# Two buffers for the high and low parts of x, values in two halves, and an own load for w_o

**Profile.** How to read it: one execution, slowest core, us unless ns; L and a number is a source line. 1 busy time by engine, 2 the same in 40 slices (tenths; PEclk the granted TensorE clock), 3 DMA queues, 4 the chain that set the end, 5 groups by cost and what they waited for, 6 DMA issues and landing times. The chain is left out here.

```text
span 2288.7 us, 80547 instructions
## 1 busy us (share of the span) xinstructions
PE 1855.4 (81%) x32778; PEld 1405.4 (61%) x32778; DVE 1675.8 (73%) x3371; ACT 1233.5 (54%) x2229; POOL 1325.2 (58%) x2356
## 2 busy tenths in 40 slices
PE   2257777479898888888888888888889888888986
PEld 1114455357676676767676766776667766766774
DVE  4455656477888878788778787878887788877774
ACT  1203455345666656565556665666665566655663
POOL 0000000386777777777677777767776777776770
PEclk9657888699999999999999999999999999999998
DMA  1001000132222232222322223222222222232220
GB/s 29 10 0 28 15 14 0 48 83 70 54 59 61 54 98 58 59 63 56 88 59 55 56 61 92 57 56 54 64 72 76 58 54 61 56 76 51 61 56 25
DMA packets 121210, 122.70 MB, mean 54 GB/s; under 512 B 54342, under 2 KB 70932, under 8 KB 120852
## 3 DMA queue, kind: packets, MB, share of 16 engines
q1 hardware_dynamic: 120852, 117.67, 20.6%
HBM read 22.14 MB, written 1.05 MB: 10 GB/s over the span
## 5 line engine op out<-in xcount | busy, mean ns | idle before, releaser
L378 POOL TENSOR_TENSOR rotated<-times_cos,times_sin 128x512 f32<-128x512 f32 x384 | 490.2, 1282 | 279.3 <-DVE times_sin L814 278.3
L459 ACT ACTIVATE squares<-bank 128x512 f32<-128x512 f32 x384 | 229.7, 598 | 422.5 <-PE bank L606 408.6
L386 POOL TENSOR_TENSOR rotated<-rotated,inv_norm 128x512 f32<-128x512 f32 x384 | 391.2, 1051 | 3.9
L604 PE MATMUL bank<-w_hi,xs_hi 128*128 128x512 f32 x576 | 294.6, 512 | 94.4 <-DVE xs_lo L800 72.4
L811 DVE TENSOR_TENSOR times_cos<-bank,rotary_tables 128x512 f32<-128x512 f32 x384 | 261.5, 681 | 115.0 <-ACT squares L459 88.2
L814 DVE TENSOR_TENSOR times_sin<-bank,rotary_tables 128x512 f32<-128x512 f32 x384 | 261.4, 681 | 0.0
L816 DVE TENSOR_REDUCE sum_squares<-squares 128x8 f32<-128x512 f32 x384 | 259.5, 676 | 0.0
L657 PE MATMUL bank<-v_windows,probT 64*32 64x64 f32 x12288 | 167.9, 225 | 94.5 <-issue 93.6
L344 POOL MEMSET three_halves<- 128x32 f32 x1 | 0.1, 125 | 421.2 <-POOLq L1271 421.2
L615 PE MATMUL bank<-ident,rotated 128*128 128x128 f32 x1536 | 234.8, 276 | 5.4 <-ACT qT L477 1.1
L605 PE MATMUL bank<-w_lo,xs_hi 128*128 128x512 f32 x576 | 231.2, 401 | 0.0
(11 more groups left out here) (235 smaller groups left out, 3808.8 us busy)
## 6 DMA issues: line engine op xcount, KB each, us to landing
v_windows<-v_tokens SPq DMA_DIRECT2D x1440, 64.0 KB
w_stage<-in_Wqkv_dram SPq DMA_DIRECT2D x36, 256.0 KB, 3.6
w_o<-in_Wo_dram SPq DMA_DIRECT2D x6, 512.0 KB
ctx_tok<-in_ctx_dram SPq DMA_DIRECT2D x8, 256.0 KB, 2.8
w<-in_W_dram SPq DMA_DIRECT2D x6, 341.0 KB
x_tok<-in_x_dram SPq DMA_DIRECT2D x8, 128.0 KB, 2.7
mask_rows<-in_mask_dram SPq DMA_DIRECT2D x8, 128.0 KB, 3.0
out_dram<-y_tok SPq DMA_DIRECT2D x8, 128.0 KB, 1.8
```

Of the source, the lines that this page charges most:

```text
L378: nc.gpsimd.tensor_tensor(U[:, f // 4, f % 4, :], tc[:, f % 2, :], ts[:, f % 2, :], ALU.add).then_inc(added.sem, 1)
L386: nc.gpsimd.tensor_tensor(v, v, r, ALU.mult).then_inc(scaled.sem, 1)
L604: nc.tensor.matmul(out, xh[:, tok], wh[:, c, :], start=True, stop=False)
```

**Timings so far.**

| what | before |
| --- | --- |
| time, median of 3 runs | 2280.86 us (2270.29 to 2283.53) |
| the profiled execution's own time | 2290.49 us |
| its span | 2288.7 us |
| granted TensorE clock, mean over the span | 0.945 |
| PE (TensorE matmuls) busy | 1855.4 us, 81% |
| DVE (VectorE) busy | 1675.8 us, 73% |
| ACT (ScalarE) busy | 1233.5 us, 54% |
| POOL (GpSimd) busy | 1325.2 us, 58% |

**Reference program.**

```python
for i in range(DEPTH):
    x = attn_layer(shift_tokens(x), Wqkv[i], q_scale[i], k_scale[i], Wo[i]) + x
    x = ffn_layer(shift_tokens(x), ln_g[i], ln_b[i], W1[i], b1[i], W2[i], b2[i]) + x

def attn_layer(x, Wqkv, qs, ksc, Wo):
    q, k, v = split_heads(x @ Wqkv)                 # 3 x 1024 columns
    q, k = l2norm(q) * qs, l2norm(k) * ksc
    q, k = rotary(q, scale), rotary(k, 1 / scale)
    out = local_attention(q, k, v)                  # windows of 32, each sees itself and the one before
    return out @ Wo

def ffn_layer(x, g, bln, W1, b1, W2, b2):
    xn = layernorm(x) * g + bln
    a, gate = jnp.split(xn @ W1 + b1, 2, -1)        # 341 + 341 columns
    return a * gelu(gate) @ W2 + b2
```

**Modification.** The high and low parts of x get two buffers each, chosen by the unit's parity. ScalarE and VectorE make them for unit i + 1 late in step i: ScalarE ahead of the exponential of the second half, VectorE ahead of the last gate. `values` is issued in two calls of 64 matmuls, with a projection between them for the second half of the tokens, and the first two `hidden` matmul groups between them for the first half. w_o is loaded with a semaphore of its own, a step earlier in the order of SyncE's queue than the feed-forward weights; the output projection waits for it alone, and the wait for the other ten loads stands in `ln_back`.

```diff
@@ -119,8 +119,8 @@
     scales = sb("qk_scales", [P, 2, 2, DH])
     base = sb("rotary_base", [P, 2, 2, NT, DH])
     tab = sb("rotary_tables", [P, 2, 2, NT, DH])
-    xh = sb("xs_hi", [P, T], F32R)
-    xl = sb("xs_lo", [P, T], F32R)
+    xh = [sb(f"xs_hi{p}", [P, T], F32R) for p in range(2)]
+    xl = [sb(f"xs_lo{p}", [P, T], F32R) for p in range(2)]
     sq = sb("squares", [P, 2, CH])
     tc = sb("times_cos", [P, 2, CH])
     ts = sb("times_sin", [P, 2, CH])
@@ -162,7 +162,8 @@
     wdma = [cnt(f"wqkv_chunk_loaded{c}", 16) for c in range(NCH)]
     whi = cnt("wqkv_hi", NCH)
     wlo = cnt("wqkv_lo", NCH)
-    fdma = cnt("ffn_weights_loaded", 16 * 11)
+    odma = cnt("w_o_loaded", 16)
+    fdma = cnt("ffn_weights_loaded", 16 * 10)
     sdma = cnt("qk_scales_loaded", 16 * 6)
     tabs = cnt("rotary_tables_made", 4)
     xs_hi = cnt("xs_hi_made", 1)
@@ -250,13 +251,17 @@
                     dst = dst.rearrange("k (g d) -> k g d", d=DH)
                 sp.dma_start(dst, src).then_inc(wdma[c].sem, 16)
 
+            def load_wo(l):
+
+                sp.wait_ge(wo_done.sem, wo_done.at(l * B, 0))
+                sp.dma_start(wo[:, :, :], wo_d[l].rearrange("(g p) n -> p g n", p=P)).then_inc(odma.sem, 16)
+
             def load_ffn(l):
 
                 sp.wait_ge(w2_done.sem, w2_done.at(l * B, 0))
                 sp.sem_inc(passed, 1)
                 sp.wait_ge(fin.sem, fin.at(l * B, 0))
                 s = fdma.sem
-                sp.dma_start(wo[:, :, :], wo_d[l].rearrange("(g p) n -> p g n", p=P)).then_inc(s, 16)
                 sp.dma_start(w1[:, :], w1_d[l]).then_inc(s, 16)
                 sp.dma_start(w2[:, 0:2, :], w2_d[l, 0:256, :].rearrange("(k p) n -> p k n", p=P)).then_inc(s, 16)
                 sp.dma_start(w2[0:FK[2][1], 2, :], w2_d[l, 256:FI, :]).then_inc(s, 16)
@@ -319,7 +324,10 @@
             load_last_chunks(0)
             for l in range(L):
                 body(l * B)
-                body(l * B + 1)
+                u = l * B + 1
+                spread_v(u, u % 2, 0)
+                load_wo(l)
+                spread_v(u, u % 2, 1)
                 load_ffn(l)
                 if l + 1 < L:
                     load_first_chunks(l + 1)
@@ -446,11 +454,11 @@
                 act.wait_ge(proj.sem, proj.at(l * B - 1, NCH + c + 1))
                 nc.scalar.activation(wh[:, c, :], wst[:, c % STAGE, :], ACT.Copy).then_inc(whi.sem, 1)
 
-            def x_hi(u, j, layer0):
-                if not layer0:
-                    act.wait_ge(fin.sem, fin.at(u - B, 2))
-                act.wait_ge(proj.sem, proj.at(u, 0))
-                nc.scalar.activation(xh[:, :], XT[:, j, 0:T], ACT.Copy).then_inc(xs_hi.sem, 1)
+            def x_hi(u):
+                j = u % B
+                act.wait_ge(fin.sem, fin.at(u - B, 2))
+                act.wait_ge(proj.sem, proj.at(u - 1, 0))
+                nc.scalar.activation(xh[u % 2][:, :], XT[:, j, 0:T], ACT.Copy).then_inc(xs_hi.sem, 1)
 
             def square(u, k):
                 f = k // 6 * 4 + k % 6
@@ -506,8 +514,8 @@
                 s1, s2, s3 = on
                 turn = i // B + 1 if j == B - 1 and i + 1 < L * B else None
                 a, b, q = i - 1, i - 2, 1 - p
-                if s1:
-                    x_hi(i, j, layer0)
+                if i == 0:
+                    x_hi(0)
                 if s2:
                     keep_qk(a, q, 2)
                 if s1:
@@ -555,6 +563,8 @@
                     square(i, 8)
                     if turn is not None:
                         split_chunk(turn, 1)
+                if s1 and i + 1 < L * B:
+                    x_hi(i + 1)
                 if s2:
                     exp(a, 1)
                 if s3:
@@ -601,9 +611,9 @@
                     pe.wait_ge(v_kept.sem, v_kept.at(uu, 2 * tt + cc - 4 + 1))
                 out = Dk[k % 2][:, :]
                 tok = slice(t * P, (t + 1) * P)
-                nc.tensor.matmul(out, xh[:, tok], wh[:, c, :], start=True, stop=False)
-                nc.tensor.matmul(out, xh[:, tok], wl[:, c, :], start=False, stop=False)
-                nc.tensor.matmul(out, xl[:, tok], wh[:, c, :], start=False, stop=True).then_inc(proj.sem, 1)
+                nc.tensor.matmul(out, xh[u % 2][:, tok], wh[:, c, :], start=True, stop=False)
+                nc.tensor.matmul(out, xh[u % 2][:, tok], wl[:, c, :], start=False, stop=False)
+                nc.tensor.matmul(out, xl[u % 2][:, tok], wh[:, c, :], start=False, stop=True).then_inc(proj.sem, 1)
 
             def turn_qk(u, f, ffn_unit=None):
                 t, c = f // 4, f % 4
@@ -644,13 +654,14 @@
                                              prob[t][:, 4 * h + g, :, :].rearrange("p a d -> p (a d)"), ident[:, :])
                 mm.then_inc(p_turned.sem, 1)
 
-            def values(u, p, t):
-                pe.wait_ge(p_kept.sem, p_kept.at(u, 2 * t + 2))
-                pe.wait_ge(v_spread[0].sem, v_spread[0].at(u, 16 * 16))
-                if t:
-                    pe.wait_ge(v_spread[1].sem, v_spread[1].at(u, 16 * 14))
-                pe.sem_inc(passed, 1)
-                for g in range(G):
+            def values(u, p, t, half):
+                if half == 0:
+                    pe.wait_ge(p_kept.sem, p_kept.at(u, 2 * t + 2))
+                    pe.wait_ge(v_spread[0].sem, v_spread[0].at(u, 16 * 16))
+                    if t:
+                        pe.wait_ge(v_spread[1].sem, v_spread[1].at(u, 16 * 14))
+                    pe.sem_inc(passed, 1)
+                for g in range(4 * half, 4 * half + 4):
                     for w in range(QW):
                         for a in range(2):
                             row = 64 * a
@@ -671,7 +682,7 @@
 
             def out_proj(u, p, ffn):
                 if ffn is not None:
-                    pe.wait_ge(fdma.sem, fdma.at(ffn, 16 * 11))
+                    pe.wait_ge(odma.sem, odma.at(ffn, 16))
                 pe.wait_ge(oT_kept.sem, oT_kept.at(u, 4))
                 pe.wait_ge(fin.sem, fin.at(u, 0))
                 for g in range(G):
@@ -684,7 +695,9 @@
                     mm = nc.tensor.transpose(E[:, t * P:(t + 1) * P], xs[:, t * P:(t + 1) * P], ident[:, :])
                 mm.then_inc(lna.sem, 1)
 
-            def ln_back(u):
+            def ln_back(u, ffn):
+                if ffn is not None:
+                    pe.wait_ge(fdma.sem, fdma.at(ffn, 16 * 10))
                 pe.wait_ge(xn_made.sem, xn_made.at(u, 2))
                 for t in range(NT):
                     mm = nc.tensor.transpose(E[:, t * P:(t + 1) * P], xn[:, t, :], ident[:, :])
@@ -724,9 +737,11 @@
                 if s1:
                     project(i, 2, new)
                 if s3:
-                    values(b, p, 1)
+                    values(b, p, 1, 0)
                 if s1:
                     project(i, 3, new)
+                if s3:
+                    values(b, p, 1, 1)
                 if s2:
                     turn_qk(a, 4)
                 if s1:
@@ -755,14 +770,16 @@
                 if s2:
                     scores(a, q, 1)
                 if s3:
-                    ln_back(b)
+                    ln_back(b, ffn)
                 if s1:
                     project(i, 8, new)
                 if s2:
-                    values(a, q, 0)
+                    values(a, q, 0, 0)
                 if s3:
                     hidden(b, 0, None)
                     hidden(b, 1, a if s2 else b)
+                if s2:
+                    values(a, q, 0, 1)
                 if s1:
                     project(i, 9, new)
                 if s2:
@@ -795,9 +812,10 @@
                 nc.vector.tensor_tensor(wl[:, c, :], wst[:, c % STAGE, :], wh[:, c, :].bitcast(F32),
                                         ALU.subtract).then_inc(wlo.sem, 1)
 
-            def x_lo(u, j):
+            def x_lo(u):
+                j = u % B
                 dve.wait_ge(xs_hi.sem, xs_hi.at(u, 1))
-                nc.vector.tensor_tensor(xl[:, :], XT[:, j, 0:T], xh[:, :].bitcast(F32), ALU.subtract).then_inc(xs_lo.sem, 1)
+                nc.vector.tensor_tensor(xl[u % 2][:, :], XT[:, j, 0:T], xh[u % 2][:, :].bitcast(F32), ALU.subtract).then_inc(xs_lo.sem, 1)
 
             def rotate(u, k):
 
@@ -890,8 +908,9 @@
                 turn = i // B + 1 if j == B - 1 and i + 1 < L * B else None
                 a, b, q = i - 1, i - 2, 1 - p
                 jb = j + 6 if isinstance(j, int) and j < 2 else j - 2
-                if s1:
-                    x_lo(i, j)
+                if i == 0:
+                    x_lo(0)
+                if s1:
                     rotate(i, 0)
                     if new:
                         split_chunk(new, 5)
@@ -940,6 +959,8 @@
                     rotate(i, 9)
                     if turn is not None:
                         split_chunk(turn, 1)
+                    if i + 1 < L * B:
+                        x_lo(i + 1)
                 if s3:
                     gate(b, 2)
                 if turn is not None:
```

**Estimate beforehand.** TensorE and VectorE, neither full, were taken to hold each other once per unit. Gains of 105, 11.4 and 20 us made 136 us, less 26 us for waits coming back elsewhere: 2281 - 110 = 2171 us, range 2130 to 2220 us.

**Effect.** The kernel needs nearly the same time, 0.5% more.

| what | before | after |
| --- | --- | --- |
| time, median of 11 runs each | 2283.05 us (2270.29 to 2288.91) | 2293.72 us (2285.77 to 2297.79) |
| ratio after / before | | 1.005, 95% interval 1.0032 to 1.0068 |
| the profiled execution's own time, its span | 2290.49, 2288.7 us | 2293.99, 2292.2 us |
| granted TensorE clock, mean over the span | 0.945 | 0.939 |

What follows compares the result with a forecast made beforehand.

Steps and rivals of the forecast that it cites:

- The step that failed: Boundary of two units: the xs_lo wait, 1.73 us, and the subtraction, some 0.45 us, both go; 105 us in 48 units.
- The subtraction "moves to where VectorE has idle time": Making xs_lo one unit earlier on VectorE: its some 0.45 us leaves the boundary and falls into idle time.
- The halves of the values: Values in two calls: breaks up 80.5 us of issue waits, counted as 20 us because prob's normalisation comes later.
- The w_o load: Ahead of the output projection: loading w_o early takes 11.4 us of waits away.
- The rival that came nearest: Copy 0.4, subtraction 0.45, late values half 0.8 us delay every unit, no boundary gain: some 2360 us; chance of slower 0.03.

**Why the prediction was wrong.**

**The main cause.** VectorE does eight rotations in a step, each of them two products that GpSimd adds up. At the boundary of two steps two chains run at once. One is the one that the change cuts: layer output, xs_lo, first projection, squares, first rotation on VectorE. The other is on GpSimd: eighth rotary add, inverse norms, four multiplies, first rotary add of the next step, 12.23 us with no gap over 0.2 us in one plain step before (a step that is neither the first, the third nor the last of a layer). VectorE's third rotation needs both, and before the change it already waited 0.45 us a plain step for GpSimd's. So the 1.12 us of TensorE's idle time and the 1.69 us of VectorE's in a plain step were slack beside a longer chain. The two buffers alone left the time at a ratio of 1.0001 (0.9976 to 1.0025). With xs_lo moved behind the last gate in the changed kernel, VectorE's wait for GpSimd grew from 15.7 to 60.3 us and the kernel took 2304.58 us; with one Newton step fewer on GpSimd besides, that wait fell to 4.6 us and the time to 2240.94 us. The same cut on GpSimd alone, in the kernel before, gave 2271.93 us.

**The step that failed: 1.73 us of VectorE's idle time and 0.45 us of subtraction, times 48, counted as gain (105 us).** This took the idle time of two engines for a chain because they wait for each other. What releases VectorE at the following rotations was not asked. The row was there to be read: a wait of the rotary product for GpSimd's add, 16.2 us in 36 occurrences, none over 0.5 us.

```profile
DVE times_cos L811 <- POOL rotated L378: 16.2, 36, 0.5
```

A small wait that comes in nearly every step marks a chain that already ends after the one being cut: a shorter xs_lo chain only makes this wait longer, and the 0.45 us is what a shorter GpSimd run could give by itself, some 20 us in 48 steps (14 us were measured). The one thing that moving xs_lo did for GpSimd's run was small: in a plain step it is 0.2 us shorter, and in the profile of the two buffers alone these steps took 0.26 us less each, while the first steps of the layers and the drain took more. GpSimd's busy share of 73% from 600 to 2150 us hid it, since its run is tight at the boundary and loose elsewhere.

**The subtraction "moves to where VectorE has idle time": it did not.** This was said of the subtraction that makes xs_lo. It went to a place where VectorE has none, and took 1.13 us instead of 0.43 us because a GpSimd add was under way. It put 1.07 us of wait ahead of the feed-forward output. This was the visible new wait and the wrong suspect: with it gone the kernel was no faster (1.0067, 1.0039 to 1.0096, against 1.005, 1.0032 to 1.0068, for the change), which fits that all of it lay beside GpSimd's run.

**The halves of the values, counted as a gain of 20 us: wrong in sign, and the reason for the slower kernel.** The prediction named the mechanism, a later last half of the values that pushes back the normalisation of prob, and mis-sized it. Before, VectorE came to the normalisation of the first half without a wait. With the half issued behind two hidden groups, it idled 0.67 us there in a plain step and came to it 27.76 us into the step (27.09 us with this half whole, means of 25 steps). This stands on the other part of the loop, from the third rotation to the eighth, which took 23.12 us and 22.57 us with this half whole. Putting that half back took 1.1% off (1.005 to 0.9941); the halves alone on the kernel before cost 0.87%. Of the issue waits that the halves remove, 80.5 to 31.5 us, the 20 us that go with this half gave nothing: with it whole they came back in a faster kernel. The split of the second half alone was not run; the kernel that keeps it, with the two buffers and the w_o load, took 0.9941 of the time before, so no loss of the whole time is shown for it.

**The w_o load: right at its place, lost in the sum.** TensorE's wait ahead of the output projection went from 13.9 us in the whole run to 0.7 us of another kind, and the five steps concerned took 7.9 us less, where 11.4 us were counted. The first steps of the layers took 8.2 us more. There GpSimd also makes the rotary tables, 2.72 us in one profile row before, ahead of its inverse norms, and the third rotation starts 10.08 us after the first projection, not 9.08 us. Why is open in part. First and last steps of the layers together took 7.8 us more in the change, 2.0 us more with the two buffers alone, 6.9 us more with the halves alone, and 8.2 us more with the first half whole, so most of it is not the buffers' and not the late first half's. The split of the second half is in all three kernels that have the large figure.

**The rival that came nearest.** The prediction's way to end slower was 2360 us, from a delayed exponential and gate and a late half. Its late half, 0.8 us a step, is the part that happened (0.67 us of idle time, about 0.5 us of step). The gate's delay happened, and the kernel was no faster without it.

**Open.** The drain of the last two units took 96.4 us and not 85.2 us, with a granted clock of 0.89 and not 0.98. The two buffers alone had 89.8 us, the halves alone 96.0 us, the change with the first half's values whole 91.9 us. Whether the later values let the clock fall, or the clock alone makes the difference, wasn't tried. Nor was the w_o load alone.

**The subtraction beside GpSimd.** xs_lo, which reads two tiles in SBUF (the memory on the core), took 1.13 us when it started 0.43 us into a GpSimd add of 1.28 us, and 0.74 us when it started 0.82 us into it, behind the last gate. At its old place it started 0.03 us ahead of a small GpSimd instruction, took 0.43 us itself, and that instruction took 0.50 us in place of 0.25 us. The Trainium skill's page "SBUF — State Buffer", section "Who interferes with whom", says that a VectorE instruction with two SBUF inputs contends with a GpSimd instruction that reads SBUF, and that whoever issues first holds the shared port for its whole instruction. The trace agrees: in all three places the one that started first kept its time and the other took longer.

**What to carry to other kernels.**

Before you count an engine's idle time as gain, look at the next few instructions behind it for a small wait on a third engine that comes in nearly every step: that engine's chain already ends last there, so the idle time is slack until its chain is cut too, and its busy share over the whole stage doesn't show it. When a new wait appears in the place of the old one, don't take it for the cause; remove it and see whether the time follows, and if it moves on to another engine, shorten that engine's run. Before you split a block of small matmuls to hide issue waits, look who waits for the block's end: here a half that came later cost more than the waits.

**What the runs showed of the hardware.**

- A VectorE subtraction of 128x256 with both inputs in SBUF took 1.13 us when it started 0.43 us into a GpSimd add of 128x512, 0.74 us when it started 0.82 us into it, and 0.43 us when it started 0.03 us ahead of a GpSimd instruction of 128x32. It ended 0.28 us after the add both times, so the difference is a wait inside the instruction, and the profile counts it as busy: VectorE's busy time from 600 to 2150 us rose from 1243.22 to 1268.35 us with the same work.
- Two blocks of 64 small matmuls with other matmuls between them met 31.5 us of issue waits where one block of 128 met 80.5 us, in the same stretch. TensorE was no faster for it: its busy time rose by 33 us, from 1358.67 to 1392.06 us, with nearly the same number of matmuls, so its busy share says little of its pace here. With the halves alone it was 1384.06 us, with the two buffers alone 1358.40 us.
- The issue waits ahead of the values go with the loading of instructions. The instruction queue moved 256 packets, 4.19 MB in all. Every one of the 87 issue waits of over 0.15 us ahead of the values after 600 us ended 1.18 to 1.60 us after such a packet had landed, and all 49 in the changed kernel ended 1.16 to 1.60 us after one. Of 2000 evenly spaced times from 600 to 2150 us 7% lie that close behind one.
